# Decoder layer on eight cores: the value product behind the first transposed probabilities, dummy products split around the masks, half of x added behind the keys, a rotation in two operations

## The chip, the cores and the metric

The kernel runs on 8 cores of one Trainium2 chip. Each core computes one of the eight batch elements, on its own and without any exchange with the others. The time is the device time of the slowest core in microseconds (us), and the median of several runs is given.

## What is computed

Each core takes one batch element: x and a context, both 128 tokens by 512. Three blocks follow one another, each with a residual and a layer norm behind it:

```
x = layernorm(x + self_attention(x))      # 32 heads of 16, 8 key/value heads, rotary, causal
x = layernorm(x + cross_attention(x))     # 32 heads of 128, 4 key/value heads, keys: context and x
x = layernorm(x + ffn(x))                 # 512 x 512 product plus top-2 of 8 low-rank experts
```

The change lies in the self-attention. Its queries, keys and values are `x @ Wq` (512 columns), `x @ Wk` and `x @ Wv` (128 columns each). Queries and keys are rotated:

```
def _apply_rope(x, cos, sin):
    x1, x2 = jnp.split(x, 2, axis=-1)
    return jnp.concatenate([x1 * c - x2 * s, x1 * s + x2 * c], axis=-1)
```

Then come the causal scores over the root of 16, a softmax over the keys, the product with the values, and the product with `Wo`.

## The kernel before

Everything is in f32. Each engine has its own instruction list, written out by hand; the order in a list is the order of execution, and semaphores (`wait_ge`) order the lists among each other. The eight PSUM banks are shared by the stages under several names.

**Loads.** SyncE issues `xt` (x transposed), two halves of the query weights for the first 256 query columns (`wq`, part 0), and the key weights; the other two halves of `wq` once the first two have landed; then, once the key weights have landed, the value weights (L301), the context and the long stream of weights for the later stages.

**GpSimd** first makes the identity `ident` (semaphore `made` at 3), the mask `maskb` (4) and the bf16 identity `identb` (5, L340), then fills `kpad` with zeros and makes other constants. From the landing of the context on it makes the low halves of the split weights, one piece of 128 x 512 after another (L363).

**TensorE** starts with `warm_up(WARM_START)`: six products of one bf16 column with 512 columns, whose result nobody reads (L417). Three masks follow (`masked`, L469: each puts the causal mask of one wave of four heads into a score bank), then `add_x` (L448), which puts x into the bank in which the output projection is summed later, so that the residual costs no addition: four products of 128 x 128 in f32, two passes each. Then the first half of the queries (`project_q(0, ...)`, L424, four products of 256 columns, two passes each), the keys (`project_k`, L432), the transposes of the rotated queries (`transpose_q(0)`, L393), a part of the other queries, the fourth mask, which waits for the scaled queries, the transposes of the keys, and the first four waves' scores (`scores(0, ...)`, L480). After the rest of the queries comes the value product (`project_v`, L441); it waits for the value weights and for a key copy whose bank it takes over.

The softmax runs in eight waves of four heads. VectorE takes a wave's maxima (L1040), ScalarE its exponentials (L813, four instructions), TensorE transposes the probabilities (`transpose_probs(w)`, L393, four transposes), ScalarE or VectorE copies them. `transpose_probs(1)` writes the bank of the value product and therefore waits until VectorE has copied the values (`values_in_blocks`, L1020, semaphore `v_copied`). The scores of waves 4 and 5 are `scores(1, (0, 1))`; they wait for the scaled second half of the queries.

**VectorE** has `rope_q(0)`, `rope_k(0)`, `rope_k(1)`, the maxima of waves 0 and 1, `rope_q(1)`, `values_in_blocks()`, the maximum of wave 2, the scaling of the second queries, the maximum of wave 3, and so on. A rotation (`rotate`) is three products and one sum (L997, L998, L999, L1014): the vector times the cosines; its right half times the negative sines; its left half times the sines. For keys the sum is done twice (L1006), into the two places of `kpad` of which each has zeros where the other has keys: heads of even and of odd number are transposed apart in this way.

Of the kernel before, what the change touches and what calls it, by code (L numbers as in the profile page):

```python
# [17 lines left out]
F32 = mybir.dt.float32  # L18
# [3 lines left out]
ALU = mybir.AluOpType  # L22
# [4 lines left out]
P = 128  # L27
B, T, D = 8, 128, 512
C = D // P


H, KV, HD = 32, 8, 16
GS = H // KV
HALF = HD // 2
KD = KV * HD
NS = KV
# [19 lines left out]
C_COS, C_SIN, C_NSIN, C_IOTA = 0, HD, HD + HALF, HD + 2 * HALF  # L56
# [25 lines left out]
def decoder(nc, x, xt_in, context, sa_wq, sa_wkv, sa_wo, stream, lora, base_b, table, out):  # L82
    with ExitStack() as ctx:
        def sbuf(name, shape, dt=F32, scope=ctx):
            return scope.enter_context(nc.sbuf_tensor(name, shape, dt))

        def sem(name):
            return ctx.enter_context(nc.semaphore(name))

        bank = [ctx.enter_context(nc.psum_tensor(f"bank{i}", [P, 512], F32)) for i in range(8)]  # L90
# [5 lines left out]
        consts = sbuf("consts", [P, C_N])  # L96
# [27 lines left out]
        sa = ExitStack()  # L124
# [2 lines left out]
        xt = sbuf("xt", [P, C, T], F32, sa)  # L127
        rot2 = sbuf("rot2", [P, 4, H // 2, HD], F32, sa)
        qrot = sbuf("qrot", [P, 2, D // 2], F32, sa)
        kpad = sbuf("kpad", [P, 2, 2, NS // 2, 2, HD], F32, sa)  # L130
        qt = sbuf("qt", [P, C, T], F32, sa)
        kt = sbuf("kt", [P, 2, 2 * T], F32, sa)
        vpad = sbuf("vpad", [P, KV, 3 * HD], F32, sa)
# [53 lines left out]
        roped_k, roped_q, v_copied = sem("roped_k"), sem("roped_q"), sem("v_copied")  # L187
# [27 lines left out]
        QB, KEYB, VALB, QTB, KTB = bank[0:2], bank[6], bank[0], (bank[5], bank[1]), (bank[0], bank[6])  # L215
        SC, WO_ACC = bank[2:6], bank[7]
        KB, VB, KXB, X1B = (bank[4], bank[0]), bank[1], bank[2], (bank[3], bank[5])
        XS, XPT, XO, XQT, XQ, XY = bank[0:2], bank[2:4], bank[4], bank[5], bank[6], bank[7]
        WARM_START, WARM_NORM = 6, 6
        X2B, FFB, AGB, LWB, IDLE = bank[0:2], bank[2:4], bank[4], bank[5], bank[6]  # L220

        def PT(w):

            return bank[6] if w % 2 == 0 else bank[0]
# [12 lines left out]
        def PT_COPIED(w):  # L237

            if w in DVE_WAVES:
                return pt_copied_dve, DVE_WAVES.index(w) + 1  # L240
            return pt_copied, ACT_WAVES.index(w) + 1
# [148 lines left out]
        def _(pe):  # L390
            def transpose_blocks(dst, srcs):
                for j, s in enumerate(srcs):
                    last = pe.transpose(dst[:, j * P:(j + 1) * P], s, ident[:])  # L393
                return last
# [25 lines left out]
            def project_q(a, chunks):  # L420
                for c in chunks:
                    if c % (C // 2) == 0:
                        pe.wait_ge(wq_in[2 * a + c // (C // 2)], 16)
                    mm = pe.matmul(QB[a][:, 0:D // 2], xt[:, c, :], wq[:, a, c, :],  # L424
                                   start=(c == 0), stop=(c == C - 1), skip_group_check=True)
                    if c == C - 1:
                        mm.then_inc(q_ready, 1)

            def project_k():
                pe.wait_ge(wk_in, 16)  # L430
                for c in range(C):
                    mm = pe.matmul(KEYB[:, 0:KD], xt[:, c, :], wkv[:, c, 0:KD], start=(c == 0), stop=(c == C - 1),  # L432
                                   skip_group_check=True)
                mm.then_inc(k_ready, 1)

            def project_v():

                pe.wait_ge(wv_in, 16)
                pe.wait_ge(kt_copied, 1)
                for c in range(C):  # L440
                    mm = pe.matmul(VALB[:, 0:KD], xt[:, c, :], wkv[:, c, KD:2 * KD], start=(c == 0), stop=(c == C - 1),  # L441
                                   skip_group_check=True)
                mm.then_inc(v_ready, 1)

            def add_x(chunks):
                pe.wait_ge(xt_landed, 16)
                for c in chunks:
                    pe.matmul(WO_ACC[:, c * P:(c + 1) * P], xt[:, c, :], ident[:], start=(c == 0), stop=False,  # L448
                              skip_group_check=True)

            def transpose_k(half):
                pe.wait_ge(roped_k, half + 1)
                transpose_blocks(KTB[half], [kpad[:, half, e].rearrange("p r e d -> p (r e d)") for e in range(2)])\
                    .then_inc(kt_ready, 1)

            def transpose_q(half):

                pe.wait_ge(roped_q, half + 1)
                transpose_blocks(QTB[half], [qrot[:, half, j * P:(j + 1) * P] for j in range(2)]).then_inc(qt_ready, 1)

            def masked(waves):

                for w in waves:
                    if w >= NS // 2:
                        pe.wait_ge(exp_done, w - NS // 2 + 1)
                    elif w == NS // 2 - 1:

                        pe.wait_ge(qt_copied, 1)
                    pe.matmul(SC[w % (NS // 2)][:], identb[:], maskb[:].unsqueeze(1).to_broadcast([P, GS, T]),  # L469
                              start=True, stop=False, skip_group_check=True)  # L470
# [14 lines left out]
            def transpose_probs(w):  # L485
                pe.wait_ge(exp_done, w + 1)
                if w == 0:

                    pe.wait_ge(kt_copied, 2)
                elif w == 1:  # L490
                    pe.wait_ge(v_copied, 1)
                elif w >= 2:
                    pe.wait_ge(*PT_COPIED(w - 2))
                transpose_blocks(PT(w), [probs[:, w % 2, j, :] for j in range(GS)]).then_inc(pt_ready, 1)
# [174 lines left out]
            warm_up(WARM_START)  # L669
            pe.wait_ge(made, 5)  # L670
            masked(range(NS // 2 - 1))
            add_x(range(C))
            project_q(0, range(C))
            project_k()
            transpose_q(0)
            project_q(1, (0,))
            masked((NS // 2 - 1,))
            transpose_k(0)
            project_q(1, (1,))
            scores(0, range(NS // 2))  # L680
            transpose_k(1)
            project_q(1, (2, 3))
            project_v()
            transpose_probs(0)
            transpose_q(1)
            transpose_probs(1)
            masked((4, 5))
# [290 lines left out]
        def _(dve):  # L978
            chain = [0]

            def link(ins):

                chain[0] += 1
                ins.then_inc(dve_chain, 1)
                dve.wait_ge(dve_chain, chain[0])
# [4 lines left out]
            def rotate(src, heads, part, beside):  # L990

                v, r1 = (t.rearrange("p (h d) -> p h d", h=heads) for t in (src, beside))
                r2 = rot2[:, part, 0:heads, :]
                cos = consts[:, C_COS:C_COS + HD].unsqueeze(1).to_broadcast([P, heads, HD])
                nsin = consts[:, C_NSIN:C_NSIN + HALF].unsqueeze(1).to_broadcast([P, heads, HALF])
                sin = consts[:, C_SIN:C_SIN + HALF].unsqueeze(1).to_broadcast([P, heads, HALF])
                dve.tensor_tensor(r1, v, cos, ALU.mult)  # L997
                dve.tensor_tensor(r2[:, :, 0:HALF], v[:, :, HALF:], nsin, ALU.mult)  # L998
                link(dve.tensor_tensor(r2[:, :, HALF:], v[:, :, 0:HALF], sin, ALU.mult))  # L999
                return r1, r2  # L1000

            def rope_k(half):

                r1, r2 = rotate(KEYB[:, half * KD // 2:(half + 1) * KD // 2], KV // 2, 2 + half, KEYB[:, 2 * KD + half * KD // 2:2 * KD + (half + 1) * KD // 2])
                for e in range(2):
                    last = dve.tensor_tensor(kpad[:, half, e, :, e, :], r1, r2, ALU.add)  # L1006
                last.then_inc(roped_k, 1)

            def rope_q(half):

                dve.wait_ge(q_ready, half + 1)
                r1, r2 = (r.rearrange("p (r j e) d -> p r j (e d)", r=NS // 2, j=2)
                          for r in rotate(QB[half][:, 0:D // 2], H // 2, half, QB[half][:, D // 2:D]))
                dve.tensor_tensor(qrot[:, half].rearrange("p (j r n) -> p r j n", j=2, r=NS // 2), r1, r2, ALU.add)\  # L1014
                    .then_inc(roped_q, 1)
# [144 lines left out]
            rope_q(0)  # L1160
            dve.wait_ge(k_ready, 1)
            rope_k(0)
            rope_k(1)
            negated_maximum(0)
            negated_maximum(1)
# [54 lines left out]
            for i in range(TOPK):  # L1220
                last = dve.tensor_scalar(gates[:, i], consts[:, C_IOTA:C_IOTA + E], topf[:, i:i + 1], None, ALU.is_equal)
# [68 lines left out]
```

## Time and profile before

| | us |
|---|---|
| median of 3 runs | 137.53 (137.14 to 138.15) |
| the profiled execution | 138.34 |
| its span on the slowest core (core 1) | 136.5 |
| spans of the eight cores | 134.3 to 136.5 |
| busy on core 1: TensorE, GpSimd, ScalarE, VectorE | 127.4, 106.3, 95.3, 86.4 |

The span is the time from the first to the last instruction of a core; it is the profiled execution of that core alone, whereas the run's time also holds what lies around it. All instruction times below are from the start of the core's span. Instructions of one kind that follow one another are one row, with their count; "idle before" is how long the engine had stood idle, and what ended the wait.

### The profile page before, as it was taken

What the parts mean: (1) busy time and instruction counts of PE and PEld (TensorE: products, weight loads), DVE (VectorE), ACT (ScalarE), POOL (GpSimd) and SP (SyncE); (2) the same over time, 40 slices, a digit from 0 to 9 for tenths busy, and PEclk for the clock granted to TensorE, in tenths of its full rate; (3) what the DMA queues carried; (4) which work ended last, traced back from release to release, by engine and by line L of the source; (5) the groups of instructions that cost most, each with busy time, mean ns of one, the idle gap of its engine ahead of it and who ended that gap; (6) DMA issues with size and microseconds to landing.
All of it is one profiled execution on the core that took longest, in us unless ns stands there. A gap on an engine that the chain in (4) does not pass through costs nothing.

```text
span 136.5 us, 2509 instructions; the slowest of 8 cores (134.3 to 136.5 us)
## 1 busy us (share of the span) xinstructions
PE 127.4 (93%) x846; PEld 103.9 (76%) x846; DVE 86.4 (63%) x209; ACT 95.3 (70%) x232; POOL 106.3 (78%) x109
## 2 busy tenths in 40 slices
PE   7789699999999999999999999999999999999940
PEld 1576576576888889898899899988999888875820
DVE  0044698675522466877867777787887987637752
ACT  4002697895798899999788886999986544505271
POOL 7000299989999999999999999999999999940000
PEclk9999999999999999999999999999999999999996
DMA  3758999997864853854754664674675000000002
GB/s 98 195 175 182 270 332 239 383 324 271 221 202 204 302 154 163 307 166 156 293 187 158 274 194 158 269 216 144 254 283 185 6 0 0 0 5 0 0 0 77
DMA packets 5682, 24.06 MB, mean 176 GB/s; under 512 B 675, under 2 KB 1955, under 8 KB 3366
## 3 DMA queue, kind: packets, MB, share of 16 engines
q1 hardware_dynamic: 5382, 23.75, 52.6%
q10 hardware_dynamic: 288, 0.15, 0.4%
q8 instruction: 7, 0.11, 0.3%
q14 instruction: 5, 0.04, 0.1%
HBM read 23.64 MB, written 0.26 MB: 175 GB/s over the span
## 4 chain that ended last, share of the span: by engine, by line
PE 82%; DMA 10%; DVE 4%; SPq 1%; issue 1%; ACT 1%; DVEq 0%; ACTq 0%
PE bank L402 58%; PE bank L393 12%; DMA wkv<-in_wkv 10%; PE bank L502 3%; PE bank L760 3%; PE bank L529 2%; PE bank L480 2%; DVE stats L1057 1%; PE bank L753 1%; PE bank L441 1%; DVE share_of L1048 1%; PE bank L766 1%; PE bank L469 1%; SPq L289 1%; DVE pt L1034 1%
## 5 line engine op out<-in xcount | busy, mean ns | idle before, releaser
L363 POOL TENSOR_TENSOR wl<-raw,wh 128x512 fp32r<-128x512 f32 x72 | 90.2, 1327 | 1.0 <-ACT wh L779 0.5
L779 ACT ACTIVATE wh<-raw 128x512 fp32r<-128x512 f32 x66 | 36.5, 630 | 0.5 <-PE bank L402 0.5
L779 ACT ACTIVATE xpth<-bank 128x512 fp32r<-128x512 f32 x16 | 9.6, 598 | 11.5 <-PE bank L393 11.5
L402 PE MATMUL bank<-wh,xtl 128*128 128x512 f32 x40 | 17.1, 426 | 0.0
L402 PE MATMUL bank<-wl,xth 128*128 128x512 f32 x40 | 15.7, 394 | 0.0
L402 PE MATMUL bank<-wh,xth 128*128 128x512 f32 x40 | 15.7, 393 | 0.0
L1140 DVE TENSOR_SCALAR xp<-bank,xsum 128x256 f32<-128x256 f32 x32 | 14.0, 480 | 0.6
L867 ACT ACTIVATE bank<-bank,xmax 128x256 f32<-128x256 f32 x32 | 14.3, 449 | 0.0
L1131 DVE TENSOR_REDUCE xmax<-bank 128x2 f32<-128x512 f32 x16 | 11.0, 686 | 3.7 <-PE bank L402 3.7
L988 DVE TENSOR_TENSOR xptl<-bank,xpth 128x512 fp32r<-128x512 f32 x16 | 11.0, 688 | 3.2 <-ACT xpth L779 3.1
L402 PE MATMUL bank<-wl,xoh 128*128 128x512 f32 x32 | 12.8, 401 | 0.0
L402 PE MATMUL bank<-wh,xoh 128*128 128x512 f32 x32 | 12.5, 390 | 0.0
L1152 DVE CAST xoh<-bank 128x256 fp32r<-128x256 f32 x16 | 6.8, 424 | 7.4 <-PE bank L402 7.2
L402 PE MATMUL bank<-wh,xol 128*128 128x512 f32 x32 | 10.7, 390 | 0.0
L352 POOL CAST cxh<-cx_raw 128x512 fp32r<-128x512 f32 x1 | 0.6, 614 | 12.5 <-DMA cx_raw<-in_context 12.5
L393 PE MATMUL bank<-ident,xp 128*128 128x128 f32 x64 | 9.7, 274 | 0.0
L402 PE MATMUL bank<-kh,xql 128*128 128x256 f32 x32 | 9.5, 297 | 0.0
L402 PE MATMUL bank<-kh,xqh 128*128 128x256 f32 x32 | 9.1, 284 | 0.0
L402 PE MATMUL bank<-kl,xqh 128*128 128x256 f32 x32 | 9.0, 283 | 0.0
L813 ACT ACTIVATE probs<-bank,smax 128x128 f32<-128x128 f32 x32 | 8.9, 377 | 0.1
L402 PEld LDWEIGHTS bank<-wh,xth 128*128 128x128 f32 x40 | 7.5, 188 | 1.8
L882 ACT ACT_TABLE_LOAD x6 | 7.7, 1283 | 1.3 <-PEq L1283 1.2
(160 smaller groups left out, 286.1 us busy)
## 6 DMA issues: line engine op xcount, KB each, us to landing
raw<-in_stream SPq DMA_DIRECT2D x17, 1024.0 KB, 6.0
raw<-in_stream SPq DMA_DIRECT2D x4, 512.0 KB, 11.7
wq<-in_wq SPq DMA_DIRECT2D x4, 256.0 KB, 4.4
wo<-in_wo SPq DMA_DIRECT2D x1, 1024.0 KB, 11.6
raw<-in_lora SPq DMA_DIRECT2D x1, 528.0 KB, 4.0
wkv<-in_wkv SPq DMA_DIRECT2D x2, 256.0 KB, 6.6
xt<-in_xt SPq DMA_DIRECT2D x1, 256.0 KB, 3.1
cx_raw<-in_context SPq DMA_DIRECT2D x1, 256.0 KB, 7.4
```

Of the source, the lines that this page charges most:

```text
L363: pool.tensor_tensor(piece(wl, n, j), piece(raw, n, j), piece(wh, n, j).bitcast(F32), ALU.subtract).then_inc(w_split, 1)
L393: last = pe.transpose(dst[:, j * P:(j + 1) * P], s, ident[:])
L402: mm = pe.matmul(o, l, r, start=(first and i == 0), stop=(last and i == len(ops) - 1), skip_group_check=True)
L502: mm = pe.matmul(o[quad * QUAD:(quad + 1) * QUAD, 0:T], stationary(w, (1 - e) * HD), pt[:, w % 4, i, :], start=(e == 0), stop=(e == 1), sk ...
L779: return act.activation(o, i, ACT.Copy, scale=scale)
L813: last = act.activation(probs[:, g % 2, i, :], SC[g % len(SC)][:, i * T:(i + 1) * T], ACT.Exp, bias=smax[:, g % len(SC), i:i + 1])
L867: last = act.activation(s, s, ACT.Exp, bias=xmax[:, u % 2, j:j + 1], accum_out=xsum[:, u % 2, 0, j:j + 1])
L882: act.activation(unread[:, i:i + 1], eps[:], function)
L988: return dve.tensor_tensor(o, whole, high.bitcast(F32), ALU.subtract)
L1131: dve.tensor_reduce(xmax[:, u % 2, :], XS[u % 2][:, :].rearrange("p (j k) -> p j k", j=2), AX_X, ALU.max, negate=True).then_inc(xmax_set, 1)
L1140: last = dve.tensor_scalar(xp[:, u % 2, j, :], XS[u % 2][:, j * KEYS:(j + 1) * KEYS], xsum[:, u % 2, 1, j:j + 1], None, ALU.mult)
L1152: dve.tensor_copy(xoh[:, u % OUT_SLOTS], XO[:, 0:2 * T]).then_inc(xo_hi, 1)
```

## The change

- `warm_up(WARM_START)` has three dummy products instead of six; two more (`WARM_X`) stand behind the three masks, ahead of `add_x`.
- `add_x` is cut in two: chunks 0 and 1 stay in their place, chunks 2 and 3 come behind `project_k` and ahead of `transpose_q(0)`.
- `transpose_probs(0)` comes ahead of `project_v` instead of behind it.
- `rotate` has one product with the sines for both halves; its output is written with the two halves of each head exchanged. The table in the constants has the sines and the negative sines beside one another already.
- `rope_k` has one sum instead of two: `kpad` has one place of 16 columns more, the four heads are written at places 0, 2, 4 and 6 of each of two runs of nine places by one instruction, and `transpose_k` reads 128 columns from column 0 and from column 128.

```diff
--- before.py
+++ after.py
@@ -127,7 +127,7 @@
         xt = sbuf("xt", [P, C, T], F32, sa)
         rot2 = sbuf("rot2", [P, 4, H // 2, HD], F32, sa)
         qrot = sbuf("qrot", [P, 2, D // 2], F32, sa)
-        kpad = sbuf("kpad", [P, 2, 2, NS // 2, 2, HD], F32, sa)
+        kpad = sbuf("kpad", [P, 2, 2, KV + 1, HD], F32, sa)
         qt = sbuf("qt", [P, C, T], F32, sa)
         kt = sbuf("kt", [P, 2, 2 * T], F32, sa)
         vpad = sbuf("vpad", [P, KV, 3 * HD], F32, sa)
@@ -216,7 +216,7 @@
         SC, WO_ACC = bank[2:6], bank[7]
         KB, VB, KXB, X1B = (bank[4], bank[0]), bank[1], bank[2], (bank[3], bank[5])
         XS, XPT, XO, XQT, XQ, XY = bank[0:2], bank[2:4], bank[4], bank[5], bank[6], bank[7]
-        WARM_START, WARM_NORM = 6, 6
+        WARM_START, WARM_X, WARM_NORM = 3, 2, 6
         X2B, FFB, AGB, LWB, IDLE = bank[0:2], bank[2:4], bank[4], bank[5], bank[6]
 
         def PT(w):
@@ -450,7 +450,7 @@
 
             def transpose_k(half):
                 pe.wait_ge(roped_k, half + 1)
-                transpose_blocks(KTB[half], [kpad[:, half, e].rearrange("p r e d -> p (r e d)") for e in range(2)])\
+                transpose_blocks(KTB[half], [kpad[:, half].rearrange("p e r d -> p (e r d)")[:, e * P:(e + 1) * P] for e in range(2)])\
                     .then_inc(kt_ready, 1)
 
             def transpose_q(half):
@@ -669,9 +669,11 @@
             warm_up(WARM_START)
             pe.wait_ge(made, 5)
             masked(range(NS // 2 - 1))
-            add_x(range(C))
+            warm_up(WARM_X, bank[5])
+            add_x(range(C // 2))
             project_q(0, range(C))
             project_k()
+            add_x(range(C // 2, C))
             transpose_q(0)
             project_q(1, (0,))
             masked((NS // 2 - 1,))
@@ -680,8 +682,8 @@
             scores(0, range(NS // 2))
             transpose_k(1)
             project_q(1, (2, 3))
+            transpose_probs(0)
             project_v()
-            transpose_probs(0)
             transpose_q(1)
             transpose_probs(1)
             masked((4, 5))
@@ -991,20 +993,17 @@
 
                 v, r1 = (t.rearrange("p (h d) -> p h d", h=heads) for t in (src, beside))
                 r2 = rot2[:, part, 0:heads, :]
-                cos = consts[:, C_COS:C_COS + HD].unsqueeze(1).to_broadcast([P, heads, HD])
-                nsin = consts[:, C_NSIN:C_NSIN + HALF].unsqueeze(1).to_broadcast([P, heads, HALF])
-                sin = consts[:, C_SIN:C_SIN + HALF].unsqueeze(1).to_broadcast([P, heads, HALF])
+                cos, sines = (consts[:, o:o + HD].unsqueeze(1).to_broadcast([P, heads, HD]) for o in (C_COS, C_SIN))
+                v4, s4, r4 = (t.rearrange("p h (u d) -> p h u d", u=2) for t in (v, sines, r2))
                 dve.tensor_tensor(r1, v, cos, ALU.mult)
-                dve.tensor_tensor(r2[:, :, 0:HALF], v[:, :, HALF:], nsin, ALU.mult)
-                link(dve.tensor_tensor(r2[:, :, HALF:], v[:, :, 0:HALF], sin, ALU.mult))
+                link(dve.tensor_tensor(r4[:, :, ::-1, :], v4, s4, ALU.mult))
                 return r1, r2
 
             def rope_k(half):
 
                 r1, r2 = rotate(KEYB[:, half * KD // 2:(half + 1) * KD // 2], KV // 2, 2 + half, KEYB[:, 2 * KD + half * KD // 2:2 * KD + (half + 1) * KD // 2])
-                for e in range(2):
-                    last = dve.tensor_tensor(kpad[:, half, e, :, e, :], r1, r2, ALU.add)
-                last.then_inc(roped_k, 1)
+                r1, r2 = (r.unsqueeze(1).to_broadcast([P, 2, NS // 2, HD]) for r in (r1, r2))
+                dve.tensor_tensor(kpad[:, half, :, 0:KV:2, :], r1, r2, ALU.add).then_inc(roped_k, 1)
 
             def rope_q(half):
```

## Rows read from the trace of the kernel before

**Rows 1.** Page, chain that ended last, shares of the span by engine

```profile
PE 82%; DMA 10%; DVE 4%; SPq 1%; issue 1%; ACT 1%; DVEq 0%; ACTq 0%
```

**Rows 2.** Spans of the cores: us from first to last instruction, mean granted TensorE clock

```profile
core 0: 135.6 us, clock 0.991
...
core 1: 136.5 us, clock 0.992
...
core 4: 135.1 us, clock 0.997
...
core 5: 134.3 us, clock 0.996
```

**Rows 3.** Core 0 in order of time: start us, us, engine line op xcount [idle before]

```profile
0.78 2.72 PE L417 MATMUL bank<-const-bfloat16-1.0 128*1 128x512 bf16 x6 [0.78 <-PEq L1283]
...
4.68 1.92 PE L448 MATMUL bank<-ident,xt 128*128 128x128 f32 x8
...
6.39 2.07 PE L424 MATMUL bank<-wq,xt 128*128 128x256 f32 x8
...
8.94 0.28 DVE L998 TENSOR_TENSOR rot<-bank,consts 128x128 f32<-128x128 f32 x1
...
9.46 0.42 DVE L1014 TENSOR_TENSOR qrot<-bank,rot 128x256 f32<-128x256 f32 x1
...
9.94 0.44 PE L393 MATMUL bank<-ident,qrot 128*128 128x128 f32 x2 [0.59 <-DVE qrot L1014]
...
13.82 2.17 ACT L813 ACTIVATE probs<-bank,smax 128x128 f32<-128x128 f32 x8
...
14.15 1.05 PE L441 MATMUL bank<-wkv,xt 128*128 128x128 f32 x8
...
15.04 0.63 PE L393 MATMUL bank<-ident,probs 128*128 128x128 f32 x4
...
16.05 0.66 PE L393 MATMUL bank<-ident,probs 128*128 128x128 f32 x4
...
17.06 1.13 PE L480 MATMUL bank<-kt,qt 32*128 32x256 f32 x8
```

**Rows 4.** The same for core 1, TensorE (PE) and VectorE (DVE)

```profile
4.62 1.05 PE L448 MATMUL bank<-ident,xt 128*128 128x128 f32 x8
...
6.44 1.99 PE L424 MATMUL bank<-wq,xt 128*128 128x256 f32 x8 [0.77 <-DMA wq<-in_wq]
...
15.41 1.16 PE L441 MATMUL bank<-wkv,xt 128*128 128x128 f32 x8 [1.12 <-DMA wkv<-in_wkv]
...
16.60 0.29 DVE L1020 COPY vpad<-bank 128x128 f32<-128x128 f32 x1 [1.00 <-PE bank L441]
...
18.03 1.13 PE L480 MATMUL bank<-kt,qt 32*128 32x256 f32 x8
```

**Rows 5.** The same for core 4

```profile
8.09 1.16 PE L432 MATMUL bank<-wkv,xt 128*128 128x128 f32 x8
...
9.49 0.44 PE L393 MATMUL bank<-ident,qrot 128*128 128x128 f32 x2 [0.25 <-DVE qrot L1014]
...
16.62 1.13 PE L480 MATMUL bank<-kt,qt 32*128 32x256 f32 x8
```

**Rows 6.** The same for core 5

```profile
8.68 0.38 PE L393 MATMUL bank<-ident,qrot 128*128 128x128 f32 x2
...
15.79 1.13 PE L480 MATMUL bank<-kt,qt 32*128 32x256 f32 x8
```

**Rows 7.** The same for GpSimd (POOL) of core 1

```profile
1.92 0.29 POOL L340 CAST identb<-ident 128x128 bf16<-128x128 f32 x1
...
29.98 82.56 POOL L363 TENSOR_TENSOR wl<-raw,wh 128x512 fp32r<-128x512 f32 x66 [0.55 <-ACT wh L779]
```

**Rows 8.** The same for TensorE of core 1 at 97.5 us

```profile
97.53 0.48 PE L402 MATMUL bank<-wh,xtl 128*128 128x512 f32 x1
```

**Rows 9.** The same for the DMA queue of SyncE (SPq) of core 0

```profile
5.45 1.02 SPq L289 DMA_DIRECT2D wq<-in_wq  x2
```

## Prediction

> **What bounds the kernel now.** I read the page first, then the spans of all cores, then the chain of waits and the order of time of the first 20 us, core by core. The profiled span is 136.5 us [rows 2]; the execution took 138.34 us, so 1.8 us lie around it, and it stands 0.8 us over the 137.53 us median of the runs. The sums below are made against it and carried to the median at the end. The chain that ended last is 82% TensorE, most of it in the products behind the self-attention [rows 1], and none of those is touched: all edits lie in the first 18 us.
>
> So first: does a shift there reach the end? The spans of the cores answer it [rows 2]. The first product of the second score round (`scores(1, (0, 1))`, L480) starts at 18.03 us on core 1, 17.06 on core 0, 16.62 on core 4, 15.79 on core 5 [rows 3 to 6]. Span minus start is 118.5, 118.5, 118.5 and 118.5 us. Whatever moves that start moves the end by the same amount. GpSimd, which makes the low weight halves without a pause, could stop this for earlier starts: its last 66 pieces take 82.56 us from 29.98, 1.25 us each [rows 7]. The query projection at 97.53 us [rows 8] needs piece 52 of these, made at 29.98 + 52 x 1.25 = 95.0, so 2.5 us are in hand. Gains under that pass through too.
>
> Second: what sets the start? It differs by core. Core 0 [rows 3] has TensorE in work from the start: the six dummy products, three mask products, eight passes that add x from 4.68 (1.92 us), eight query passes from 6.39. Core 1 does the same eight x passes in 1.05 us [rows 4]: on core 0 TensorE ran at the lower of its two levels (1.2 GHz) until about 6.5 us, on core 1 it rose to 2.4 GHz by 4.6, both after the same unbroken work. The granted clock printed for these stretches is 1.00 on both, so here the durations tell the level. The Trainium skill ("TensorE: Matmul & The Clock Gate", The HAM clock gate) says the same of kernels generally: how many products run cold at the start varies from run to run of one kernel. Core 1 lost nothing there, but its query weights came at 6.4 us and its value weights at 15.4, so `project_v` waited 1.12 us; it is the slowest core for that. Core 4 and core 5 wait for key weights (the key product of core 4 starts at 8.09 [rows 5], well behind its queries).
>
> **The change part by part.** (1) *Dummy and x products ahead of the queries.* Before, the queue reaches the x products at 4.68 us. Three dummies end near 0.78 + 3 x 0.43 = 2.07 us; the masks wait for `made` 5, the bf16 identity, which ends at 1.92 + 0.29 = 2.21 us [rows 7], and then take 3 x 0.43 = 1.29; two dummies 0.86: the x products are reached at 4.4, 0.3 us earlier. Only half of them are left: cold 0.86 instead of 1.71 us. On core 0 that makes 5.25 us, but the query weights land at 5.45, where the third weight transfer, which waits for that landing, is issued [rows 9]. The queries then start at 5.45 instead of 6.39, cold until 6.6 (1.15/0.43 = 2.7 passes), the other 5.3 at 0.22, plus 0.16 for the tail of the last (a pass lasts 0.38), make 7.92 us instead of 6.39 + 2.07 = 8.46: 0.54 us gained, less if a product more runs cold. With part 3 that is 0.6. On core 1, bound by query weights at 6.4, nothing is gained; on core 4 the keys wait for weights at 8.04, so nothing either.
>
> (2) *Half of x behind the keys.* Four warm passes at 0.11 us, 0.44 us. On core 0 TensorE waits 0.59 us for `qrot` there [rows 3], which covers them (without that cover they cost 0.44). On core 4 the wait is 0.25 us [rows 5]; the queries and so `qrot` were early, and the transposes then stand behind key product plus x: 8.09 + 1.00 + 0.44 = 9.53 against 9.49. On core 5 there is no wait before the transposes at 8.68 [rows 6]: it loses the full 0.44, but it had 1.3 us to spare against core 0.
>
> (3) *Fused rotation.* The two half products, of 128 elements and 0.28 us each, start at 8.94, and the sum behind them at 9.46, 0.52 us later [rows 3]; one product of 256 elements should be like that sum, 0.42 us long, and with the 0.04 us to its successor 0.46: 0.06 us gained on the query chain. The trace has no VectorE write with reversed blocks; bounds: as fast as the plain one (0.06 gained), or each of its halves still paid (0). I take 0.06. By the Trainium skill ("Vector Engine (DVE) Microarchitecture Reference", Measured stream behaviour on trn2) an instruction less saves some 75 ns, an estimate that agrees with these rows. The key rotation also loses an instruction of two in its additions; its reader stands on TensorE's queue behind the query transposes, a query pass and a mask that waits for the scaled queries, so I count nothing for it. The memset of `kpad` grows by an eighth, GpSimd waits for a transfer afterwards: nothing.
>
> (4) *Value product behind the first transposed probabilities.* This is the large one. `transpose_probs(0)` waits for the exponentials of wave 0. On core 0 these start at 13.82, eight take 2.17, so four are done at 13.82 + 3 x 0.26 + 0.38 = 14.98, and the transposes run at 15.04 [rows 3]. The value product ran from 14.15 to 15.04: it filled exactly the wait for the exponentials. Now TensorE stands idle there for 0.89 us, the transposes run 15.04 to 15.48, the value product to 16.37. Queued behind it: `transpose_q(1)`, then `transpose_probs(1)`, which writes the value product's bank and waits for `v_copied`. Core 1 shows this stretch where VectorE is free: value product at 15.41, copy at 16.60 (0.03 behind the end of a product of 1.16 us; core 0's takes 1.05, so 1.08) and 0.29 long [rows 4]. So on core 0: value product 15.48, copy 16.56 to 16.85, second transposes 16.90, and from them to the scores 17.06 - 16.05 = 1.01 us as before: 17.91 against 17.06. Loss 0.85 us. VectorE's side (the copy, the maximum queued behind it, the scaled queries) comes out at 17.8, just under it. On ScalarE the third wave's exponentials start some 1 us later, at 17.5, and are read 1.1 us behind the scores' start: hidden. Bounds for this term: 0, if the value weights land when the transposes end anyway, and 0.89 plus the 0.44 of the transposes ahead, 1.33, if nothing behind it is covered; near the row of core 0 I keep 0.85. On core 1 the transposes run at 14.95 in its wait for weights and end by 15.42; the value product starts at 15.42 instead of 15.41 and has only 2.43 instead of 2.62 us behind it: 17.85, a gain of 0.18.
>
> **The sum**, start of `scores(1)` before and after (the gain of parts 1 to 3, then part 4):
> core 0: 17.06 - 0.60 + 0.85 = 17.31; core 1: 17.85; core 4: 16.62 + 0.04 + 0.85 = 17.51; core 5: 15.79 + 0.44 + 0.85 = 17.08. The cores come closer together and the slowest stays core 1: 138.34 - 0.18 = 138.16 us for an execution like the profiled one. The runs at the median are 0.8 us shorter, just what is left when no core has late value weights and core 0 (17.06 against 18.03) is slowest. There core 4 becomes slowest: 17.51 - 17.06 = +0.45, so 137.53 + 0.45 = 138.0 us. Between both I predict 137.9 us, no change that can be told: about 1% is the least a measurement of this kernel tells from none.
>
> **Rivals.** *Late weights decide (0.18).* If in most executions some core has value weights later than 15 us, the order saves it the 0.18 us (a little more with part 3), and cold cores gain from part 1: 137.53 - 0.2 = 137.3. For it: core 1. Against it: core 0 took its value product with no wait for weights, and the starts of cores 4 and 5 leave no room for one [rows 3, 5, 6].
> *The full price (0.12).* The order costs 0.85 and the front gives nothing on the core that counts, because weights or x land late there: 137.53 + 0.85 = 138.4. For it: cores 4 and 5 gain nothing. Against it: a core late for weights ahead is not the one that is cold.
> *The clock (0.09), on the slower side.* TensorE now works until about 4.9 us and waits to 6.4 on a core like 1, where it waited 0.77 us before; also 0.2 us before the masks. If that break leaves it at 1.2 GHz, the eight query passes take 3.4 instead of 1.75 us and `qrot` comes 1.65 later; behind the value product's new place nothing covers that: 137.53 + 1.65 = 139.2, more if it stays low for the keys. It decides once a core's x and query weights are more than about 1 us apart and its clock has not risen before. Against it: core 1 waited 1.12 us at 14.3 and its scores behind it took the same 1.13 us as core 0's. The same page of the Trainium skill (HAM oscillation) has waits between bursts take the clock back; the row of core 1 does not show that.
> *The front decides (0.05)*: every slow core is a cold one and part 4 is covered by late transfers: 137.53 - 0.6 = 136.9.
> Forecast: 0.56, itself 137.6 to 138.3.
>
> **Range and chances.** 137.0 to 138.8 us leaves out the clock case and part of the front case. Faster by over 1% (under 136.2) 0.03; slower by over 1% (over 138.9) 0.10, the clock case; within 1% 0.87.
>
> **What would show it.** Right: on cores without late weights an idle TensorE of 0.9 us ahead of `transpose_probs(0)`, the value product right behind it, `scores(1)` 2.87 us after the first transposes instead of 2.02; on cold cores four x passes ahead of the queries and a query start near their weights' landing; one product fewer in each rotation on VectorE. Wrong: query passes of 0.43 us beyond the third, more than 0.44 us between key product and query transposes with `qrot` ready, a reversed product over 0.5 us, or span minus the start of `scores(1)` away from 118.5.

## The result, and the profile after

| | us |
|---|---|
| kernel before, median of 13 runs | 137.57 (137.14 to 139.22, and one of 154.10) |
| changed kernel, median of 13 runs | 138.41 (137.88 to 139.81) |
| ratio | 1.0071, 95% interval 1.0044 to 1.0097 |
| profiled execution of the changed kernel | 138.17, its span 136.4 on core 1 |

The change costs 0.7%: 0.98 us by the ratio, 0.84 us between the two medians. The ratio is taken over the fast runs alone, without the one of 154.10 us. The interval excludes 1, so the cost can be told, small as it is. It is inside the range and inside the bound of 1%, and 0.5 us above the 137.9 that was predicted.

The spans of the cores, with the granted clock, of the same cores as in [rows 2]:

```profile
core 0: 135.7 us, clock 0.988
core 1: 136.4 us, clock 0.993
...
core 4: 136.3 us, clock 0.987
core 5: 135.5 us, clock 0.999
```

They have come closer together: 135.2 to 136.4 us over the eight cores, where it was 134.3 to 136.5. Core by core the two profiles are two single executions, in which the weights landed at other times, so the difference of one core is not the effect of the change alone. Core 0 in order of time, the rows that answer to [rows 3] (start us, us, engine, line, operation):

```profile
4.61 1.22 PE L448 MATMUL bank<-ident,xt 128*128 128x128 f32 x4
...
5.62 2.18 PE L424 MATMUL bank<-wq,xt 128*128 128x256 f32 x8
...
8.28 0.41 DVE L999 TENSOR_TENSOR rot<-bank,consts 128x256 f32<-128x256 f32 x1
...
8.53 0.61 PE L448 MATMUL bank<-ident,xt 128*128 128x128 f32 x4
...
8.73 0.42 DVE L1013 TENSOR_TENSOR qrot<-bank,rot 128x256 f32<-128x256 f32 x1
...
9.21 0.44 PE L393 MATMUL bank<-ident,qrot 128*128 128x128 f32 x2
...
11.21 1.15 PE L480 MATMUL bank<-kt,qt 32*128 32x256 f32 x16
...
14.29 0.66 PE L393 MATMUL bank<-ident,probs 128*128 128x128 f32 x4 [0.70 <-ACT probs L815]
...
14.78 1.06 PE L441 MATMUL bank<-wkv,xt 128*128 128x128 f32 x8
...
15.87 0.29 DVE L1019 COPY vpad<-bank 128x128 f32<-128x128 f32 x1 [1.03 <-PE bank L441]
...
16.31 0.63 PE L393 MATMUL bank<-ident,probs 128*128 128x128 f32 x4 [0.25 <-DVE vpad L1019]
...
17.30 1.13 PE L480 MATMUL bank<-kt,qt 32*128 32x256 f32 x8
```

The x products start at 4.61, only 0.07 us earlier than before, but just four passes of them are left there, and the queries start at 5.62 instead of 6.39. The sines take one product of 0.41 us, and the sum begins 0.45 us behind its start. The four other x passes (8.53) end before the query transposes (9.21). Then the new order: TensorE waits 0.70 us for the exponentials, transposes at 14.29, and the value product follows at 14.78. The second transposes wait 0.25 us for the copied values. From the first scores to the second ones, L480 to L480, it is 17.30 - 11.21 = 6.09 us. It was 17.06 - 11.93 = 5.13 us on core 0 before, whose key product and first scores were these:

```profile
8.30 1.05 PE L432 MATMUL bank<-wkv,xt 128*128 128x128 f32 x8
...
11.93 1.15 PE L480 MATMUL bank<-kt,qt 32*128 32x256 f32 x16
```

Cores 1 and 4, which answer to [rows 4] and [rows 5]:

```profile
8.43 1.16 PE L432 MATMUL bank<-wkv,xt 128*128 128x128 f32 x8 [0.91 <-DMA wkv<-in_wkv]
9.42 0.61 PE L448 MATMUL bank<-ident,xt 128*128 128x128 f32 x4
9.87 0.38 PE L393 MATMUL bank<-ident,qrot 128*128 128x128 f32 x2
...
17.91 1.13 PE L480 MATMUL bank<-kt,qt 32*128 32x256 f32 x8
```

```profile
5.62 2.68 PE L424 MATMUL bank<-wq,xt 128*128 128x256 f32 x8
...
17.81 1.13 PE L480 MATMUL bank<-kt,qt 32*128 32x256 f32 x8
```

Core 1 had its value weights in time here and yet starts `scores(1)` at 17.91, about as late as before with weights that came at 15.4. Its key product waited 0.91 us for weights, and the query transposes then follow the four x passes with no wait between, so there x behind the keys costs its full 0.44 us. On core 4 the eight query passes took 2.68 us instead of the 1.89 of a train at the upper level, so about four of them ran at the lower level ("cold" from here on). Span minus this start is 118.4 to 118.5 us on all eight cores, as before: a delay ahead of it comes through in full.

### The profile page after: what moved, and what is told of

Its sections match the earlier page's. It is cut to its first block, busy times and chain, and to the rows that moved or that the text cites. A ratio compares the mean times of both kernels' runs of the same rounds, so it can differ in the third digit from the quotient of the medians.

```text
span 136.4 us, 2501 instructions; the slowest of 8 cores (135.2 to 136.4 us)
## 1 busy us (share of the span) xinstructions
PE 127.8 (94%) x845; PEld 103.2 (76%) x845; DVE 85.9 (63%) x203; ACT 95.4 (70%) x232; POOL 106.3 (78%) x109
## 4 chain that ended last, share of the span: by engine, by line
PE 85%; DMA 5%; DVE 4%; ACT 2%; issue 1%; SPq 1%; DVEq 0%; ACTq 0%
PE bank L402 58%; PE bank L393 12%; DMA wkv<-in_wkv 5%; PE bank L502 3%; PE bank L762 3%; PE bank L480 2%; PE bank L529 2%; DVE stats L1056 1%; PE bank L469 1%; PE bank L755 1%; PE bank L432 1%; ACT probs L815 1%; DVE share_of L1047 1%; PE bank L441 1%; PE bank L424 1%
## 5 line engine op out<-in xcount | busy, mean ns | idle before, releaser
L352 POOL CAST cxh<-cx_raw 128x512 fp32r<-128x512 f32 x1 | 0.6, 614 | 12.3 <-DMA cx_raw<-in_context 12.3
```

## The experiments

All ratios are against the kernel before on the same chip. Times between the two score rounds, "S0 to S1" below, are from the first pass of `scores(0)` to that of `scores(1)`.

**1. The new order alone.**

```diff
-            project_v()
             transpose_probs(0)
+            project_v()
```

> The kernel before with part 4 alone: transpose_probs(0) ahead of project_v. Theory (the value product had filled the wait for the exponentials of wave 0 on every core whose value weights are there): between the first pass of scores(0) and of scores(1) 6.1 us instead of 5.13 on all cores, TensorE idle 0.7 to 0.9 us ahead of transpose_probs(0), time +0.9 us, ratio 1.0065. Rival (late value weights decide, the order costs only where nothing binds): ratio 0.998 to 1.001.

Ratio 1.0073 (1.0050 to 1.0096), median 138.56 us: the whole cost of the change, from a swap of two lines. S0 to S1 is 6.1 us on all eight cores. TensorE of its slowest core, core 2:

```profile
11.95 1.15 PE L480 MATMUL bank<-kt,qt 32*128 32x256 f32 x16
...
13.30 1.03 PE L424 MATMUL bank<-wq,xt 128*128 128x256 f32 x4
15.03 0.66 PE L393 MATMUL bank<-ident,probs 128*128 128x128 f32 x4 [0.70 <-ACT probs L813]
15.53 1.06 PE L441 MATMUL bank<-wkv,xt 128*128 128x128 f32 x8
...
17.06 0.63 PE L393 MATMUL bank<-ident,probs 128*128 128x128 f32 x4 [0.26 <-DVE vpad L1020]
...
18.05 1.13 PE L480 MATMUL bank<-kt,qt 32*128 32x256 f32 x8
```

The wait of 0.70 us in the third row and that of 0.26 us in the fifth are both new. The ratio lies wholly above the rival's 0.998 to 1.001, so the rival is ruled out.

**2. The front alone** (dummies and x).

```diff
-        WARM_START, WARM_NORM = 6, 6
+        WARM_START, WARM_X, WARM_NORM = 3, 2, 6
-            add_x(range(C))
+            warm_up(WARM_X, bank[5])
+            add_x(range(C // 2))
             project_q(0, range(C))
             project_k()
+            add_x(range(C // 2, C))
```

> The kernel before with parts 1 and 2 alone: three dummy products ahead of the masks and two behind, half of x behind the keys. Theory: slow cores that start cold gain up to 0.6 us, cores that wait for key weights lose up to 0.44, the slowest core's start of scores(0) comes 0.1 to 0.3 us earlier; ratio 0.998. Rival (the shorter early work or x behind the keys is what made the change slower): ratio 1.002 to 1.006, with query passes of 0.43 us beyond the third or scores(0) later than 11.9 us on the slowest core.

Ratio 1.0017 (0.9990 to 1.0043): nothing that can be told, and no gain. Its core 7:

```profile
4.60 1.22 PE L448 MATMUL bank<-ident,xt 128*128 128x128 f32 x4
5.61 2.43 PE L424 MATMUL bank<-wq,xt 128*128 128x256 f32 x8
7.93 1.16 PE L432 MATMUL bank<-wkv,xt 128*128 128x128 f32 x8
```

The queries start 0.78 us earlier than core 0's before (6.39 us, [rows 3]), but two or three of their passes are cold (2.43 us instead of 1.89), and the keys behind them, at 7.93, come only 0.37 us ahead of core 0's before (8.30).

**3. The rotation alone** (`rotate` with one product of the sines, one key sum; the last part of the diff above).

> The kernel before with part 3 alone, the fused rotation and the single key sum. Theory: 0.07 us less from the cosine product to the query sum, ratio 0.9995 to 1.000. Rival (the product with its two halves written in exchange is slow): a product of over 0.5 us and a ratio above 1.001.

Ratio 0.9988 (0.9973 to 1.0002), so at most a small gain, and none is shown. VectorE of core 0:

```profile
8.81 0.43 DVE L996 TENSOR_TENSOR bank<-bank,consts 128x256 f32<-128x256 f32 x1 [8.81 <-PE bank L424]
9.15 0.41 DVE L997 TENSOR_TENSOR rot<-bank,consts 128x256 f32<-128x256 f32 x1
9.60 0.42 DVE L1011 TENSOR_TENSOR qrot<-bank,rot 128x256 f32<-128x256 f32 x1
```

The product with exchanged halves (L997) takes 0.41 us, the straight product with the cosines (L996) 0.43 and the straight sum (L1011) 0.42: writing in exchange costs nothing.

**4. Everything but the new order.**

```diff
-            transpose_probs(0)
             project_v()
+            transpose_probs(0)
```

> The changed kernel with part 4 undone: the value product ahead of transpose_probs(0) again, parts 1 to 3 kept. Theory: what is left is the gain of parts 1 to 3, 0.1 to 0.4 us, ratio 0.998, and 5.1 us from scores(0) to scores(1) on cores without late value weights. Rival (the front costs): ratio 1.003 or more.

Ratio 1.0014 (0.9997 to 1.0032), median 138.02 us; S0 to S1 is 5.13 us again on all cores. So the order is the cost, from this side too, and no gain of the other parts together is seen. One reason shows on its core 1, the slowest:

```profile
5.17 1.22 PE L448 MATMUL bank<-ident,xt 128*128 128x128 f32 x4 [0.49 <-DMA xt<-in_xt]
6.18 3.43 PE L424 MATMUL bank<-wq,xt 128*128 128x256 f32 x8
9.45 1.05 PE L432 MATMUL bank<-wkv,xt 128*128 128x128 f32 x8
...
13.02 1.15 PE L480 MATMUL bank<-kt,qt 32*128 32x256 f32 x16
```

x landed at 5.1 us, TensorE had waited 0.49 us for it, and all eight query passes ran at 0.43 us: the clock stayed at its lower level to about 9.5 us, where the keys take 1.05 us, the time of the upper level. (The granted clock printed for 0 to 10 us is 1.00, so here too the durations tell the level.) The first scores start at 13.02 there, against 10.5 to 11.8 on the other seven. This is what the clock rival of the prediction feared, on one core of eight, though not by its condition: the queries follow x without a break here; it is x itself that came late. Nor does a wait ahead of x decide it alone. Core 5 of the same execution waited 1.24 us for x, and its four x passes behind that wait took 0.71 us, where cold ones take 1.22.

**5. A mask moved up**, on top of experiment 4.

```diff
             transpose_probs(0)
+            masked((4,))
             transpose_q(1)
             transpose_probs(1)
-            masked((4, 5))
+            masked((5,))
```

> As the kernel with parts 1 to 3 and the values first, but the mask of wave 4 is moved up behind transpose_probs(0), into TensorE's wait for the second rotated queries. Theory (from the end of the exponentials of wave 1 on, TensorE's queue of transposes and two masks sets the start of scores(1), VectorE's scaling of the queries ends 0.2 us earlier): scores(1) starts 0.2 us earlier, 4.9 us behind scores(0), ratio 0.9965 against the kernel before. Rival (VectorE's scaling binds): no more than 0.05 us earlier, ratio as without the move.

Ratio 1.0014 (0.9993 to 1.0035). The step itself is as forecast, here on core 0:

```profile
11.38 1.15 PE L480 MATMUL bank<-kt,qt 32*128 32x256 f32 x16
...
14.96 0.38 PE L469 MATMUL bank<-maskb,identb 128*128 128x512 bf16 x1
...
16.30 1.13 PE L480 MATMUL bank<-kt,qt 32*128 32x256 f32 x8
```

It is 4.92 us from scores to scores instead of 5.13, on seven of the eight cores; core 4, whose value product waited 0.50 us for its weights, has 5.12 and starts `scores(1)` last, at 16.93. The time does not show the step. The spans are 118.5 to 118.9 us longer than each core's own start of `scores(1)`, but the extra does not lie in the computing. On core 7 the last instruction of the layer norm ends 0.11 us earlier than on core 6 of experiment 4 (132.56 against 132.67 us); the output's transfer behind it lasts 2.9 us instead of 2.5, and so the span is 0.3 us longer. Why that transfer was longer, and whether it is in most runs, is not shown.

**6 and 7. Value weights issued one transfer later**, with the old order and the new.

```diff
-            sp.dma_start(wkv[:, :, KD:2 * KD], sa_wkv[:, :, KD:2 * KD]).then_inc(wv_in, 16)
             sp.dma_start(cx_raw[:], context).then_inc(cx_in, 16)
+            sp.dma_start(wkv[:, :, KD:2 * KD], sa_wkv[:, :, KD:2 * KD]).then_inc(wv_in, 16)
```

> The kernel before with the value weights' transfer issued behind the context's instead of ahead of it, so that they land later on every core. Theory: landing at 14 to 16 us, TensorE waits for them ahead of project_v by 0 to 2 us on most cores, time +0.5 to +1 us. Rival: the transfers share the engines so that the landing moves little, and the time stays within 0.2 us.

> The same late value weights, with transpose_probs(0) ahead of project_v. Theory (the price of the new order goes to nothing once the value weights land later than the end of the transposes, and turns to a gain of at most 0.2 us): within 0.2 us of the kernel with late value weights and the old order, against +0.9 with weights in time. Rival (the new order costs in any case): again 0.9 us more than the old order.

The edit did not do what it was for. Behind the context the value weights were still there in time, and only core 7 waited:

```profile
13.71 1.16 PE L441 MATMUL bank<-wkv,xt 128*128 128x128 f32 x8 [0.17 <-DMA wkv<-in_wkv]
```

Old order 1.0017 (0.9993 to 1.0042), new order 1.0073 (1.0046 to 1.0099), medians 137.61 and 138.56 us: with weights in time the order costs its 0.9 us a second time. What it does with late weights needed experiments 11 and 12.

**8. No dummy products at the start**, on top of experiment 4.

```diff
-        WARM_START, WARM_X, WARM_NORM = 3, 2, 6
+        WARM_START, WARM_X, WARM_NORM = 0, 0, 6
```

> As the kernel with parts 1 to 3 and the values first, but no dummy products at the start at all. Theory (the early dummy products decide when TensorE's clock rises): the rise comes some 1 to 3 us later on most cores, query passes at 0.43 instead of 0.22 us, scores(0) 0.5 to 1.7 us later on the slowest core, ratio 1.004 to 1.012. Rival (the masks and x products suffice): ratio as with the dummies, within 0.1 us.

Ratio 1.0125 (1.0101 to 1.0149). The slowest core, core 2:

```profile
5.58 1.91 PE L424 MATMUL bank<-wq,xt 128*128 128x256 f32 x4
8.23 2.08 PE L424 MATMUL bank<-wq,xt 128*128 128x256 f32 x4 [0.74 <-DMA wq<-in_wq]
10.10 1.82 PE L432 MATMUL bank<-wkv,xt 128*128 128x128 f32 x8
...
14.14 1.15 PE L480 MATMUL bank<-kt,qt 32*128 32x256 f32 x16
```

All eight query passes ran at the lower level (1.91 and 2.08 us for four each), and most of the eight key passes too (1.82 us, where a train at the upper level takes 1.05); its first scores start at 14.14. Over the cores the start of the first scores lies between 11.0 and 14.1 us, with dummies (experiment 4) between 10.5 and 13.0. On every core some query passes were cold here, 2.8 us or more for the eight, while with dummies five of eight cores had none or nearly none (1.89 to 1.99). So less early work brings the rise of the clock later, and it costs most on the core whose x or weights come late.

**9. Rotation and mask without the front.** Experiment 3 with the mask of experiment 5.

> The kernel before with the fused rotation and the mask of wave 4 moved up behind transpose_probs(0); dummies, x and the value product as in the kernel before. Theory (the front of the change brings a later rise of the clock on some cores and so gave its gain back; the other two pieces have no such price): scores(1) 4.92 us behind scores(0), ratio 0.997 to 0.9985, the fastest of all versions. Rival (0.2 us there are taken back by a later wait): ratio 0.9985 to 1.000 and span minus scores(1) of 118.7.

Ratio 0.9990 (0.9949 to 1.0031), median 137.40 against 137.69 us. All eight cores have 4.92 us from scores to scores, and the lowest median of all versions goes with it, but the interval holds 1: no gain is shown. The rival's 118.7 us is met on average (118.5 to 118.8), but not by a later wait of the engines. The last instruction of the layer norm ends 115.8 to 115.9 us behind `scores(1)` on all cores, as before the change (115.9 to 116.0); again it is the output's transfer that lasts longer, 2.6 to 3.0 us instead of 2.6.

**10. Half of x behind the keys, six dummies kept.**

```diff
-            add_x(range(C))
+            add_x(range(C // 2))
             project_q(0, range(C))
             project_k()
+            add_x(range(C // 2, C))
```

> The kernel before with half of x behind the keys alone; the six dummy products stay ahead of the masks. Theory (moving x away is a gain on cold cores and fills waits, the shorter dummy work is what exposes the clock): scores(0) of the slowest core 0.2 to 0.5 us earlier than 11.9, ratio 0.997 to 0.999. Rival (x behind the keys costs as much on cores late for key weights as it brings): ratio 0.999 to 1.002.

Ratio 1.0008 (0.9979 to 1.0036), as its rival had it. Core 6 starts its scores last, at 11.90, although TensorE rose early:

```profile
5.04 1.03 PE L424 MATMUL bank<-wq,xt 128*128 128x256 f32 x4
7.30 1.13 PE L424 MATMUL bank<-wq,xt 128*128 128x256 f32 x4 [1.23 <-DMA wq<-in_wq]
...
11.90 1.15 PE L480 MATMUL bank<-kt,qt 32*128 32x256 f32 x16
```

The queries start at 5.04, and then wait 1.23 us for the second half of their weights. Time made ahead of the queries is spent in waits for the second half and for the keys.

**11 and 12. Value weights behind the stream's first keys**, old order and new.

```diff
-            sp.dma_start(wkv[:, :, KD:2 * KD], sa_wkv[:, :, KD:2 * KD]).then_inc(wv_in, 16)
...
                 elif n == XV:
+                    sp.dma_start(wkv[:, :, KD:2 * KD], sa_wkv[:, :, KD:2 * KD]).then_inc(wv_in, 16)
                     sp.dma_start(wo[:], sa_wo).then_inc(wo_in, 16)
```

> The kernel before with the value weights' transfer moved behind the first keys of the stream, so that they land at 15 to 18 us. Theory: project_v waits 1 to 4 us on every core, scores(1) starts 2.62 us behind its first pass, time 139 to 141 us. Rival: they land before 14 us all the same, and nothing moves.

> The same, with transpose_probs(0) ahead of project_v. Theory (with late weights the transposes are done in the wait): scores(1) starts 2.5 us behind the first pass of project_v instead of 2.62, on cores whose value product waits for weights; the new order is at most 0.1 us the faster. Rival (the whole 0.45 us of the transposes is saved): 2.2 us.

Now they are late on every core. Core 1 of the old order:

```profile
17.38 1.16 PE L441 MATMUL bank<-wkv,xt 128*128 128x128 f32 x8 [3.07 <-DMA wkv<-in_wkv]
...
20.00 1.13 PE L480 MATMUL bank<-kt,qt 32*128 32x256 f32 x8
```

Core 2 of the new order:

```profile
17.62 1.16 PE L441 MATMUL bank<-wkv,xt 128*128 128x128 f32 x8 [2.31 <-DMA wkv<-in_wkv]
...
19.26 0.63 PE L393 MATMUL bank<-ident,probs 128*128 128x128 f32 x4 [0.26 <-DVE vpad L1020]
...
20.25 1.13 PE L480 MATMUL bank<-kt,qt 32*128 32x256 f32 x8
```

From the value product to the second scores: 20.00 - 17.38 = 2.62 us in the old order, 20.25 - 17.62 = 2.63 in the new (core 6 of the new order has 2.63 as well). Where the transposes came out of the chain, the wait for the copied values (0.26 us) came in. With late weights the order brings nothing; 2.5 was expected and missed as well. The old order was executed once and the new one twice (145.84 and 146.71 us), so their times are not compared. The one of the old order took 144.63 us where 139 to 141 were expected. Its slowest core waited 5.08 us for the value weights, more than the 1 to 4 us of the expectation, and the last section shows what was lost on top of that.

## Why the prediction was right, and where it was off

The direction was right, and so was the mechanism of the large term, the order. The size was low: 0.37 us more was forecast and 0.84 to 0.98 came. The measured 138.41 us lies above the 137.6 to 138.3 us that the forecast kept for itself, and on the rival "the full price", which had 138.4 us and a chance of 0.12: the order costs its whole price, and the front gives nothing on the core that counts. So it was the width of the range, 137.0 to 138.8, that held the result, and not the sum.

*The path.* "Whatever moves that start moves the end by the same amount" held on every core of the change: 118.4 to 118.5 us. In experiments 5, 6, 9 and 10 span minus start goes up to 118.9 or 119.1 us. Apart from one core (core 3 of experiment 10) the computing still ends 115.8 to 116.0 us behind the start there, and the rest is the output's transfer, of 2.6 to 3.0 us.

*Part 4, the order: mechanism right, size a little low.* 0.85 us was summed, the S0 to S1 time rose by 6.09 - 5.13 = 0.96 us, and experiment 1 gives 1.0073, 1.0 us. The idle stretch reads 0.70 and not 0.89: the trace counts it from the end of the passes before, the sum from the moment at which the value product could have been issued behind them, 0.16 us sooner; that is one and the same wait. From the first transposes to `scores(1)` it is 17.30 - 14.29 = 3.01 us where 2.87 was taken. The terms that were short are two: from the transposes to the value product 0.49 us (0.44 was taken), and from the start of the values' copy to the second transposes 0.44 us (0.34 was taken).

*The gain of 0.18 us with late weights: wrong.* 2.43 us behind the value product were taken from core 0's shorter train of passes (1.05 us). Behind a wait the train takes 1.16 us, the second transposes come 0.10 us later behind the copy than was taken, and experiments 11 and 12 give 2.62 and 2.63. So "core 1: 17.85" would have been about 18.04, and the rival built on that step had no ground. That core 1 of the change starts at 17.91, near 17.85, is chance: its value weights were in time there. Experiment 1 decides it anyway: 1.0073 where the rival had 0.998 to 1.001.

*Parts 1 and 2, the front: the step that failed.* The 0.45 us of a case without a late core are 0.85 for the order less 0.40 that the front was to take from the slowest core (core 0 at 17.06 before, core 4 at 17.51 after). That gain does not reach the time: experiment 2 has 1.0017 (0.9990 to 1.0043), experiment 4 1.0014 for all parts but the order. On core 0 itself it was there, and larger than summed: its keys start at 7.64 instead of 8.30, its first scores, with the rotation, at 11.21 instead of 11.93, 0.72 us where 0.60 was taken. With 0.96 instead of 0.85 for the order this gives 17.30, and the sum's 17.31 is so near only because two misses cancel. The 0.3 us that splitting the dummies was to bring were 0.07 (x at 4.61 instead of 4.68); the rest came from the x passes moved away.

Why does it not reach the time? Three things take the gain, and all are seen. The second half of the query weights or the key weights are late next (1.23 us on core 6 of experiment 10, 0.91 us on core 1 after the change). More passes run cold (2.68 us on core 4 after, all eight on core 1 of experiment 4). And x behind the keys costs its 0.44 us where the keys were late (core 1 after). The first was readable before: SyncE issues the value weights when the key weights have landed, at 6.99 to 8.06 us over the cores of the kernel before, and four of its eight cores (4 to 7) start the key product within 0.03 us of that. The first scores of the latest core start at 11.7 to 12.3 us in the eight profiles with the old front, and at 11.55, 11.81, 11.81 and 13.02 us in the four with the new one: a little earlier as a rule, and once much later. How much each of the three takes over many runs was not measured apart, and no run has the split dummies alone.

*Part 3, the rotation: the step was right.* 0.45 us to the sum's start where 0.46 was taken; 0.07 us would be a ratio of 0.9995, and 0.9988 with its interval is in keeping with that, though also with no gain.

*The clock rival:* its mechanism is real, but it met one core in one profile and not the median. Its condition, x and query weights more than about 1 us apart, was not what brought it (experiment 4 above). Three of the 13 runs of the changed kernel took over 139 us (139.07, 139.60, 139.81), and in each of them one core stands out, with a span of 137.3, 137.8 and 138.0 us, 0.8 to 1.2 us above the next. Less 118.5 and 6.1 us these are first scores at 12.7 to 13.4 us, like the 13.02 of experiment 4's core 1. Whether the clock did it there too is not shown, as these runs have no trace. Nor are they a mark of the change: of the 22 runs of the kernel before beside experiments 9 and 10 four took 139.2 to 140.0 us, each with one core at 137.4 to 138.2 us. The query passes on core 0 and core 4 of the change both began at 5.62 and took 2.18 and 2.68 us. The Trainium skill ("TensorE: Matmul & The Clock Gate", The HAM clock gate) has the count of cold products vary from run to run of one kernel; these two rows show the like between the cores of one execution.

*The mix.* 137.9 stood between a case with a core late for value weights (0.18 gained) and one without (0.45 lost). Both halves were too low: the first counts a gain that is not there, and the second lets the front take 0.40 us, of which the time shows nothing. With the order at 0.96 and the front at nothing, 137.57 + 0.96 = 138.5 us, against the 138.41 measured.

## What to carry to other kernels

A product that needs nothing but its own data and stands ahead of an instruction that waits is the filling of that wait: before swapping the two, read the idle time that ends last at the later one, and what the moved product's reader waits for. A gain worked out at the head of a chain that lives on transfers is worth only the distance to the next landing; read the landings of all cores, not of the one that is slowest in one profile. With eight cores and the slowest counting, a step that helps seven cores and exposes one can come out as nothing or a loss.

## What the runs showed of the hardware

The eight x passes, which do the same work after the same instructions, took 1.05 to 1.92 us over the cores of one execution [rows 3, 4]. Without dummies the first scores of the slowest core came 2.2 us later than the kernel before's (14.14 against 11.93), and the time went up by 1.2%.

A wait for data can take the clock back in the middle of the kernel. Core 1 of experiment 11 waited 3.07 us and went on at its upper level (value product and scores above, granted clock 1.00 throughout); cores 3 and 6 did not:

```profile
19.14 2.07 PE L441 MATMUL bank<-wkv,xt 128*128 128x128 f32 x8 [5.08 <-DMA wkv<-in_wkv]
...
24.13 1.34 PE L480 MATMUL bank<-kt,qt 32*128 32x256 f32 x8
```

```profile
16.78 2.08 PE L441 MATMUL bank<-wkv,xt 128*128 128x128 f32 x8 [2.67 <-DMA wkv<-in_wkv]
```

On core 3 the product took 2.07 us, the granted clock is 0.50 from 19 to 24 us, and 4.99 us passed to the second scores instead of 2.62. Its value product started 1.76 us later than core 1's, and the scores behind it 4.13 us later. The Trainium skill ("TensorE: Matmul & The Clock Gate", HAM oscillation) tells of the same fall behind waits for DMA, and core 3's rows agree with it. The length of the wait does not settle the case, though: core 6 waited only 2.67 us, less than core 1, and its granted clock is 0.50 from 17 to 19 us, with 2.08 us for the product.

A VectorE product of 256 elements whose output is written with blocks of eight exchanged takes 0.41 us, as long as one written straight (0.43, experiment 3).
